# A cross-network tower whose broadcast tiles are laid out in two bands of partitions instead of sixteen stripes

### Which function is being tuned?

```python
e = stack([tbl_f[ids[:, f]] for f in range(32)], axis=1)      # 512 x 32 x 16
x0 = xk = e
for W in (W0, W1, W2):                                        # (32, h, 64), h = 32, 64, 64
    xk = relu(einsum('bmd,bhd,mhk->bkd', x0, xk, W))
    outs.append(sum(xk, axis=2))
z = concatenate(outs, axis=1)                                 # 512 x 192
h = relu(concatenate([z, dense_ctx], axis=1) @ W_top1 + b_top1)
h = relu(h @ W_top2 + b_top2)
y = h @ W_top3
```

### What was edited?

A tile of x0b now holds two fields: tile t holds field t in partitions 32 to 95 and field t + 16 in partitions 0 to 31 and 96 to 127. A group of two tiles is loaded by three transfers instead of one, of 64, 32 and 32 partitions, each of which reads one stretch of 8 KB (two rows) for all its partitions. 32 rows are stored for each pair instead of 48. The weights of layers 1 and 2 follow the new order: eight transfers issued by ScalarE's queue instead of 44 issued by SyncE's. Products, matmuls and their order stay.

```diff
-ROWS = M + M // 2
-STRIPE = P // 16
-W_LOADS = sum(1 + (2 * a + NT > M) for a in range(P // STRIPE))
+BANDS = ((0, (M, P - M)), (NT, (0, M)), (NT, (P - M, P)))
...
-        x0_dram = nc.dram_tensor("x0_dram", (NCH, 2, ROWS, PAIR), f32, kind="Internal").ap()
+        x0_dram = nc.dram_tensor("x0_dram", (NCH, 2, M, PAIR), f32, kind="Internal").ap()
...
-                sp.dma_start(x0_dram[c, p], x0_rows[K * p:K * p + ROWS, :]).then_inc(x0_stored[p], 16)
+                sp.dma_start(x0_dram[c, p], x0_rows[M * p:M * p + M, :]).then_inc(x0_stored[p], 16)
...
-                src = x0_dram[c, p, TG * g:TG * g + M, :].rearrange("(a s) n -> a (s n)", s=TG)
-                src = src.rearrange("a (o n) -> a o n", o=1).to_broadcast([P // STRIPE, STRIPE, TG * PAIR])
-                sp.dma_start(x0b[:, p, TG * g:TG * (g + 1), :].rearrange("p t n -> p (t n)"), src)\
-                    .then_inc(x0b_in[p][g], 16)
+                for first, (lo, hi) in BANDS:
+                    src = x0_dram[c, p, first + TG * g:first + TG * (g + 1), :].rearrange("(o m) n -> o (m n)", o=1)
+                    sp.dma_start(x0b[lo:hi, p, TG * g:TG * (g + 1), :].rearrange("p t n -> p (t n)"),
+                                 src.to_broadcast([hi - lo, TG * PAIR])).then_inc(x0b_in[p][g], 16)
...
-            def load_weights(w_sb, w, loaded):
-
-                fields = w.rearrange("(m a b) k -> a b m k", m=M, b=STRIPE)
-                for a in range(P // STRIPE):
-                    rows_of = w_sb[STRIPE * a:STRIPE * (a + 1), :, :]
-                    below = min(NT, M - 2 * a)
-                    sp.dma_start(rows_of[:, 0:below, :], fields[a % STRIPE, :, 2 * a:2 * a + below, :])\
-                        .then_inc(loaded, 16)
-                    if below < NT:
-                        sp.dma_start(rows_of[:, below:NT, :], fields[a % STRIPE, :, 0:NT - below, :])\
-                            .then_inc(loaded, 16)
-
-            load_weights(w1_sb, w1, w1_in)
-            load_weights(w2_sb, w2, w2_in)
...
+            for w_sb, w, loaded in ((w1_sb, w1, w1_in), (w2_sb, w2, w2_in)):
+                for quarter, first in enumerate((NT, 0, 0, NT)):
+                    half = w[first * K:(first + NT) * K, :].rearrange("(t q h) k -> q h t k", q=2, h=M)
+                    act.dma_start(w_sb[quarter * M:(quarter + 1) * M, :, :], half[quarter % 2]).then_inc(loaded, 16)
...
-                    pool.wait_ge(x0b_in[p][t // TG], 16 * (c + 1))
+                    pool.wait_ge(x0b_in[p][t // TG], 16 * len(BANDS) * (c + 1))
```

More of the change, by code:

```diff
@@ L146, in cin_tower @@
         parts_t = sb("parts_t", [P, COLS], bf16)
-        x0_rows = sb("x0_rows", [P, PAIR])
+        x0_rows = sb("x0_rows", [2 * M, PAIR])
         x_pool = sb("x_pool", [P, 2, PAIR])
@@ L307, in _ @@
                 if i >= AHEAD:
-                    sp.wait_ge(x0b_in[(i - AHEAD) // NG][(i - AHEAD) % NG], 16)
+                    sp.wait_ge(x0b_in[(i - AHEAD) // NG][(i - AHEAD) % NG], 16 * len(BANDS))
                 load(0, p, g)
@@ L414, in save_x0 @@
                 act.wait_ge(spread_done, 2 * c + p + 1)
-                act.activation(x0_rows[K * p:K * p + ROWS, :], q_ps[0:ROWS, :], ACT.Copy).then_inc(x0_rows_done, 1)
+                act.activation(x0_rows[M * p:M * p + M, :], q_ps[0:M, :], ACT.Copy).then_inc(x0_rows_done, 1)
             def squares(c, p, tiles=range(NT0)):
@@ L431, in squares @@
                         act.wait_ge(x0_rows_done, 2 * c + p + 1)
-                        act.activation(layer0_z(n, first)[0:M, :], x0_rows[K * p:K * p + M, :],
+                        act.activation(layer0_z(n, first)[0:M, :], x0_rows[M * p:M * p + M, :],
                                        ACT.Square).then_inc(z_a_made, 1)
@@ L657, in chunk @@
                         if count.vector[ph, TG * (t // TG)] == k:
-                            dve.wait_ge(x0b_in[p][t // TG], 16 * (c + 1))
+                            dve.wait_ge(x0b_in[p][t // TG], 16 * len(BANDS) * (c + 1))
                         dve.wait_ge(z_v_free, c * VN + k + 1)
@@ L669, in _ @@
             dve.wait_ge(spread_done, 1)
-            dve.tensor_copy(x0_rows[0:ROWS, :], acc[0:ROWS, :, :].rearrange("p n c -> p (n c)")).then_inc(x0_rows_done, 1)
+            dve.tensor_copy(x0_rows[0:M, :], acc[0:M, :, :].rearrange("p n c -> p (n c)")).then_inc(x0_rows_done, 1)
             dve.wait_ge(z_a_free, RING_A + NT0)
@@ L797, in _ @@
                     spread_to(first_q[3], 3, 0).then_inc(q_ready, 1)
-            pe.wait_ge(w1_in, 16 * W_LOADS)
-            pe.wait_ge(w2_in, 16 * W_LOADS)
+            pe.wait_ge(w1_in, 64)
+            pe.wait_ge(w2_in, 64)
             chunk(0, FIRST, False)
```

### Where does the old version spend its time?

How to read it: one execution, slowest core, us unless ns; L and a number is a source line. 1 busy time by engine, 2 the same in 40 slices (tenths; PEclk the granted TensorE clock), 3 DMA queues, 4 the chain that set the end, 5 groups by cost and what they waited for, 6 DMA issues and landing times.

```text
span 469.3 us, 4583 instructions
## 1 busy us (share of the span) xinstructions
PE 347.2 (74%) x1417; PEld 101.5 (22%) x1428; DVE 307.6 (66%) x263; ACT 166.6 (36%) x222; POOL 266.0 (57%) x194
## 2 busy tenths in 40 slices
PE   0037469575798796745999797658999967579997
PEld 0032012121322222101322231112223311113233
DVE  3432484593848997438997587259997944569940
ACT  1055325242436244602635344305445461012113
POOL 3777765489478878235678883453822214347620
PEclk9999759899799999998999898777999995789999
DMA  7405999999359999993089999990199999940200
GB/s 140 68 6 110 212 210 209 212 226 229 91 115 216 217 217 219 223 215 68 1 177 216 220 219 217 223 215 1 31 223 223 223 223 223 223 96 2 67 1 0
DMA packets 22633, 73.09 MB, mean 156 GB/s; under 512 B 11188, under 2 KB 13752, under 8 KB 14360
## 3 DMA queue, kind: packets, MB, share of 16 engines
q1 hardware_dynamic: 16120, 70.63, 69.1%
q0 software_dynamic: 4096, 1.06, 2.2%
q10 hardware_dynamic: 2400, 1.19, 1.1%
HBM read 71.29 MB, written 1.57 MB: 155 GB/s over the span
## 4 chain that ended last, share of the span: by engine, by line
DMA 42%; DVE 13%; PE 12%; issue 10%; POOL 7%; ACT 6%; another core or an unknown queue 6%; SPq 4%; DVEq 0%; POOLq 0%; ACTq 0%
DMA x0b<-x_dram 38%; DVE z_v L660 8%; PE acc L729 7%; SPq L256 3%; POOL rows L341 3%; POOL z_g L367 2%; DVE features L600 2%; DMA rows<-table,ids_sb 2%; ACT parts L403 2%; PE q_ps L827 2%; POOL z_g L356 2%; ACT parts L475 1%; ACT x_ps L444 1%; DVE rows L583 1%
## 5 line engine op out<-in xcount | busy, mean ns | idle before, releaser
L660 DVE TENSOR_TENSOR z_v<-x_ps,x0b 128x1024 f32<-128x1024 f32 x197 | 229.6, 1218 | 83.3 <-DMA x0b<-x_dram 69.2
L729 PE MATMUL acc<-z_v,w_sb 128*64 128x512 f32 x808 | 218.2, 655 | 51.6 <-DVE z_v L660 47.4
L356 POOL TENSOR_TENSOR z_g<-x_pool,x0b 128x1024 f32<-128x1024 f32 x59 | 140.3, 2391 | 137.2 <-DMA x0b<-x_dram 61.2
L341 POOL DMA_INDIRECT rows<-table,ids_sb x96 | 92.2, 960 | 29.3 <-issue 26.1
L729 PEld LDWEIGHTS acc<-z_v,w_sb 128*64 128x64 f32 x808 | 55.8, 145 | 197.2 <-DVE z_v L660 99.0
L729 PE MATMUL acc<-z_g,w_sb 128*64 128x512 f32 x236 | 69.5, 675 | 34.0 <-POOL z_g L356 33.8
L444 ACT ACTIVATE x_ps<-acc 64x512 f32<-64x512 f32 x58 | 33.1, 570 | 87.3 <-PE acc L729 86.8
L367 POOL DMA_INDIRECT z_g<-table,ids_first x32 | 32.8, 1024 | 15.4 <-issue 9.4
L444 ACT ACTIVATE x_pool<-acc 64x512 f32<-64x512 f32 x64 | 37.9, 592 | 1.8 <-DVE x_ps L630 0.9
L729 PE MATMUL acc<-z_a,w_sb 128*64 128x512 f32 x140 | 36.2, 611 | 0.0
L729 PEld LDWEIGHTS acc<-z_g,w_sb 128*64 128x64 f32 x236 | 15.7, 146 | 75.5 <-POOL z_g L356 55.6
(11 more groups left out here) (57 smaller groups left out, 134.2 us busy)
## 6 DMA issues: line engine op xcount, KB each, us to landing
x0b<-x_dram SPq DMA_DIRECT2D x64, 1024.0 KB, 29.0
x_dram<-x_rows SPq DMA_DIRECT2D x8, 192.0 KB, 2.5
rows<-table,ids_sb POOLq DMA_INDIRECT x96, 9.0
w_sb<-w SPq DMA_DIRECT2D x18, 32.0 KB
z_g<-table,ids_first POOLq DMA_INDIRECT x32, 2.6
x0b<-w_top SPq DMA_DIRECT2D x1, 512.0 KB, 3.8
x0b<-w ACTq DMA_DIRECT2D x1, 256.0 KB, 4.7
x0b<-w_t ACTq DMA_DIRECT2D x1, 256.0 KB, 5.2
```

Source lines behind the costliest of these rows:

```text
L341: pool.indirect_dma_start(rows[:, f, :], None, table, bass.IndirectOffsetOnAxis(ids_sb[:, f:f + 1], 0)).then_inc(gathered, 16)
L356: pool.tensor_tensor(z_g[:, k % RING_G, :], x_pool[:, p, :], x0b[:, p, t, :], ALU.mult).then_inc(z_g_made, 1)
L660: dve.tensor_tensor(z_v[:, k % RING_V, :], x_ps[:, p, :], x0b[:, p, t, :], ALU.mult).then_inc(z_v_made, 1)
L729: last = pe.matmul(acc[grp * K:(grp + 1) * K, p, :], w, z[:, grp * GRP:(grp + 1) * GRP], start=start, stop=stop)
```

### How fast was the old version?

| | |
|---|---|
| time, median of 3 runs | 472.62 us (470.88 to 476.83) |
| profiled execution: its own time | 471.12 us |
| profiled execution: span | 469.3 us |
| TensorE matmul busy | 347.2 us (74%) |
| VectorE busy | 307.6 us (66%) |
| GpSimd busy | 266.0 us (57%) |
| ScalarE busy | 166.6 us (36%) |
| DMA traffic | 73.09 MB, mean 156 GB/s |
| mean granted TensorE clock | 0.916 |

### What was expected?

The prediction took the x0b load stream at about 220 GB/s as the bound; four bursts, each 6.5 us longer, add 26 us to 472.6, giving 499 us, between 462 and 560.

### What happened to the run time?

The kernel now needs 6.9% less time.

The kernel after takes 440.92 us (median of 4 runs, 436.0 to 446.76), beside 471.75 us (469.61 to 476.83) for the kernel before on the same chip. The ratio is 0.931, with a 95% interval of 0.926 to 0.936: it is faster by 7%.

The account below looks back on a forecast made before the run.

Parts of the forecast that it names:

- what bounds the kernel: Loads of x0b, from the first load on: their stream at about 220 GB/s sets the pace, 76 us per group.
- What can move the end is where the bytes come from: Source of x0b loads: all engines reading one 8 KB stretch lowers the rate about 8%, 76 us become 82 per group.
- The rival: x0b loads: one shared stretch is served faster than sixteen, 260 GB/s, 76 us fall to 65, about 445 us; faster 0.15.
- The prediction's sum: Whole kernel: three periods and the first burst each lose 6.5 us, 26 us added to 472.6, giving 499 us.
- Three issues instead of one per 1 MB: Queue issuing x0b loads: 0.54 us each, 1.6 us per 1 MB that takes 4.8 us, so hidden.
- the shorter store and the new weight loads: Store of 32 rows instead of 48, weights in eight transfers instead of 44: both worth under 1 us.

### Why was the prediction wrong?

**The main cause.** The loads of x0b got faster because of the partitions that each transfer writes. In the kernel before, an 8 KB packet takes 613 ns in the median, and 1% of the packets take under 350 ns; in the kernel after, whose transfer of 64 partitions goes to 32 to 95, it is 522 ns and 19%. The stream rises from 220 and 219 to 240 and 257 GB/s from 154 to 203 us and from 247 to 296 us. With only the bands moved to 0 to 63, 64 to 95 and 96 to 127 (the weights follow), everything else as after, the kernel took 477.63 us at 216 GB/s, against 440.92 us. That run shows that the destination is the cause. Why it is, is inferred: packets of about 610 ns where two engines share one way into SBUF, and of about 310 ns where they do not, fit all the runs, but no record tells which engine wrote which partition.

**Right: what bounds the kernel.** The prediction said that the loads' stream sets the pace, with engines that are full at 220 GB/s. The gain came just there: the DMA share of the chain of waits fell from 42% to 25%, VectorE's wait for these loads fell from 69.2 to 35.1 us, and the long waits for loads in the chain from 49 to 35 us and less.

**Wrong: the step that failed.** The prediction said "What can move the end is where the bytes come from", and expected one shared stretch of HBM to be some 8% slower than sixteen, 26 us in all. It looked at one end of the transfers alone. That term measured nothing clear of the noise: with nearly one source, the kernel before took 471.94 us against 471.39 us, and with sixteen sources the kernel after kept its gain (444.80 us). The destination stands in no term of the prediction, which says only that the change leaves "the 8 KB per partition" alone; it was what moved the time.

**The sign in the profile before.** Sixteen engines that are full all the time at 220 GB/s spend 8192 B x 16 / 220 GB/s = 596 ns on a packet. Nothing on the page shows that the same packet can take 310 ns, but the trace holds a few packets that did: 81 of the 8,192 took between 300 and 350 ns. A full DMA share says that engines hold packets, not that they move them at their best.

**The rival had the time, not the reason.** The prediction gave 445 us and 260 GB/s for the case that one shared stretch is served faster than sixteen. Both are close to what came, but by luck: with nearly one stretch in place of sixteen, the striped loads kept their rate (221 and 218 GB/s).

**The size.** The mean packet went from 597 to 499 ns. Times 8,192 packets over 16 engines, the stream shrank from 306 to 256 us, by 50 us, and the time by 31. The prediction's sum counted every microsecond of the stream in the time; about six in ten came through. The times of the stores that open each group's stream show where (start us, us, what), before and then after:

```profile
38.86 0.35 SPq L248 DMA_DIRECT2D x_dram<-x_rows  x1
...
132.08 2.71 SPq L248 DMA_DIRECT2D x_dram<-x_rows  x2
...
234.12 2.73 SPq L248 DMA_DIRECT2D x_dram<-x_rows  x2
...
336.09 2.73 SPq L248 DMA_DIRECT2D x_dram<-x_rows  x2
```

```profile
39.12 0.37 SPq L245 DMA_DIRECT2D x_dram<-x_rows  x1
...
135.68 2.75 SPq L245 DMA_DIRECT2D x_dram<-x_rows  x2
...
234.13 2.75 SPq L245 DMA_DIRECT2D x_dram<-x_rows  x2
...
327.64 2.75 SPq L245 DMA_DIRECT2D x_dram<-x_rows  x2
```

The first group, with at most two groups of tiles under way, gains nothing here (93.2 us before, 96.6 after; the granted clock from 41 to 75 us was 0.75 before and 0.64 after). The next two take 98.4 and 93.5 us instead of 102.0 each, and the last stretch to the end of the span gives most (133.2 to 117.3 us). The rate differs as well: the mean packet takes 526 ns in the second group's burst (139 to 212 us) and 460 ns in the last (328 to 394 us). Why the bursts differ is open.

**The small terms.** Three issues instead of one per 1 MB were called hidden, and the shorter store and the new weight loads worth under 1 us. With the bands moved back to 0 to 63, the rest of the change left the kernel 1.2% (0.5 to 1.9%), some 6 us, slower than before. A slightly slower stream (603 against 597 ns for the mean packet) can account for about 3 us of that; what each of the others costs was not measured. The issues are not wholly hidden, though: the queue that issues the loads has 4% of the chain of waits in the kernel before and 7% with nearly one source for its stripes, and 12 to 13% in the kernel after, in the same with sixteen sources and in the same with the bands moved.

### What carries over to other kernels?

Look at both ends of a transfer: when DMA engines are full at well under what their packets can do, ask which partitions are written at the same time. Where the layout allows it, try a broadcast load as one transfer to 128 partitions whose source is one stretch, without an outer shape of sixteen; in this kernel such a load ran at 407 GB/s, the striped one at 220. Where it doesn't, try the bands at other partitions: the same three transfers ran at 216 GB/s or at 240 and more. And a full DMA share is no proof of a best rate: compare the time of one packet with the fastest that the trace holds.

### What did the runs show of the hardware?

- An 8 KB packet from HBM into a partition took 309 ns at the fastest in the kernel before and 311 ns in the median with one transfer from one stretch to all 128 partitions (26 GB/s for each engine). It took about 610 ns in the median in the kernel before and in the kernel after with its 64 partitions at 0 to 63. The Trainium skill, page "SBUF — State Buffer", section "Door 1: The DMA port swizzle", has 27.2 GB/s for a port; the trace agrees nearly, with 8192 B / 309 ns = 26.5 GB/s.
- The same three transfers, of 64, 32 and 32 partitions, go at different speeds by where they write: with the 64 at 0 to 63 and the others behind it the stream ran at 216 GB/s, with the 64 at 32 to 95 and the others at 0 to 31 and 96 to 127 at 240 to 257 GB/s.
- Sixteen engines that all read the same 8 KB of HBM are not held up by it at this rate: with one transfer from one stretch they moved 407 GB/s.
- Two kinds of transfer of 8 KB into each of the same 128 partitions, from the same few KB, ran at 221 and at 407 GB/s; the source had the shape 16 times 8 in one and 128 in the other.
- The busy share of the DMA engines was the same (1.02 to 1.03) at 220 and at 407 GB/s; the time of a packet tells the two apart.
